# A two-way ConvLSTM scan: h split on GpSimd, tanh results in PSUM, three bank pairs, an earlier hand-over

### Which function is being tuned?

```python
# stage 1, per window of 64 nodes: 1x1 conv, nearest 9 of 64 nodes, edge features
h = gelu((concat([x_i, x_j - x_i]) @ ew.T + eb) * es + et)
x = fc2(max over the 9 neighbours of h) + x
# stage 2: for each direction, row after row
gates = conv1d(concat([x_row, h]), w_mid, width 3) + b
i, f, g, o = split(gates)
c = sigmoid(f) * c + sigmoid(i) * tanh(g)
h = sigmoid(o) * tanh(c)
# then
y = w_proj @ concat([hs_forward, hs_backward])
out = relu(batch_norm(y)) + x
```

### What was edited?

- The copy of h into `ht` moves from ScalarE to GpSimd, and the subtraction that forms the low part from VectorE to GpSimd (`h_parts`).
- tanh of i and f is written in place in its PSUM bank, tanh of the cell goes to the bank of g and o, and the product of i and g to the bank of i and f. Only tanh of g and o stays in SBUF.
- The gates rotate through three pairs of banks, and `x_part` no longer waits for the tanhs. ScalarE takes tanh(i, f) ahead of tanh(g, o) in each half-step. The first `h_part` of each direction leaves out the six matmuls of the high part, h being zero.
- Stage 1 takes the window rows in the order 0, 3, 2, 1. The scan's weights are loaded two turns earlier and are split within the last three turns, a mask of 0 and -1 (`rests`) standing in for the four transfers that moved the low parts. TensorE starts the scan's first `x_part` when the last gelu but one is done; the last group's fc2 and residual are put within steps 0 and 1.
- In stage 1's turns fc2 comes behind the third gather and `edges` ahead of it. The scan's loops are six steps long, and steps 14 to 31 are written out.

```diff
@@ -151,11 +151,8 @@
...
-            tif = a("tif", [P, 2, B * W], F32)
             tgo = a("tgo", [P, 2, B * W], F32)
             cu = a("cu", [P, 2, B * W], F32)
-            cv = a("cv", [P, 2, B * W], F32)
-            tc = a("tc", [P, 2, B * W], F32)
...
@@ -175,9 +172,14 @@
...
-        p_y = (p_edge[:, 0], p_edge[:, 1])
-        p_last = p_out
-        p_comb = p_keys
+        banks = ((pz[:, 0], pz[:, 1]), (pz[:, 2], pz[:, 3]), (p_edge[:, 0], p_edge[:, 1]))
+        def gate_banks(k, d):
+            return banks[(2 * k + d) % 3]
+        p_y = (p_keys[:, :], p_out[:, :])
+        p_last, p_comb = gate_banks(30, 1)
...
@@ -231,9 +233,13 @@
         def slots(first, g):
-            wr, p = g // PAIRS, g % PAIRS
+            wr, p = place(g)
             return xh[first:first + C, reg(wr * WS, 0, WS), 0:(W + 1) * B] \
                 .rearrange("c r (h n) -> c h r n", h=2)[:, :, :, reg(p * (W + 1), 1, W)]
+        def place(g):
+            return g // PAIRS * 3 % WROWS, g % PAIRS
...
@@ -625,9 +627,9 @@
                 on(1, edges_rest)
                 on(1, own)
                 gather(g, 1, b)
+                on(2, edges)
+                gather(g, 2, b)
                 on(-1, fc2)
-                gather(g, 2, b)
-                on(2, edges)
                 gather(g, 3, b)
                 on(4, keys)
...
-            def x_part(s, d, b, n=None):
-                if later(s):
-                    pe.wait_ge(S["tanh_if"], s * 2 + (d - 1))
+            def x_part(s, d, k, n=None):
                 if n is not None:
-                    pe.wait_ge(S[f"x_twin{d}{b}"], n * 32 + 32)
+                    pe.wait_ge(S[f"x_twin{d}{k % 2}"], n * 32 + 32)
                 for m in range(2):
-                    if m and later(s):
-                        pe.wait_ge(S["tanh_go"], s * 2 + (d - 1))
                     for t in range(TAPS):
                         rhs = xh[:, reg(row_of(s, d), 0, 1), t:t + (W + 1) * B] \
                             .rearrange("p o (b w) -> p (o b) w", w=W + 1)[:, :, 0:W]
-                        pe.matmul(pz[0:TOP, 2 * d + m, :], w_xh[:, 0, d, m, t], rhs, start=(t == 0), stop=False)
-            def h_part(s, d):
+                        pe.matmul(gate_banks(k, d)[m][0:TOP, :], w_xh[:, 0, d, m, t], rhs, start=(t == 0), stop=False)
+            def h_part(s, d, k):
                 if later(s):
                     pe.wait_ge(S["h_top"], s * 2 + (d - 1))
...
@@ -687,17 +684,17 @@
                 def moving(t, rows, k):
                     return t[rows, d, k:k + (W + 1) * B].rearrange("p (b w) -> p b w", w=W + 1)[:, :, 0:W]
-                for t in range(TAPS):
-                    for m, src in ((0, ht), (1, he)):
-                        rows = slice(HALF * m, HALF * m + C)
-                        pe.matmul(pz[0:TOP, 2 * d + m, :], w_e[rows, d, m, t], moving(src, rows, t),
-                                  start=False, stop=False)
                 if later(s):
+                    for t in range(TAPS):
+                        for m, src in ((0, ht), (1, he)):
+                            rows = slice(HALF * m, HALF * m + C)
+                            pe.matmul(gate_banks(k, d)[m][0:TOP, :], w_e[rows, d, m, t], moving(src, rows, t),
+                                      start=False, stop=False)
                     pe.wait_ge(S["h_lo"], s * 2 + (d - 1))
                 pe.wait_ge(S[f"x_third{d}"], s * 16 + 16)
                 for m in range(2):
                     for t in range(TAPS):
-                        mm = pe.matmul(pz[0:TOP, 2 * d + m, :], w_xh[:, 1, d, m, t], moving(ht, slice(0, P), t),
+                        mm = pe.matmul(gate_banks(k, d)[m][0:TOP, :], w_xh[:, 1, d, m, t], moving(ht, slice(0, P), t),
                                        start=False, stop=(t == TAPS - 1))
                     mm.then_inc(S["gates"], 1)
...
@@ -712,49 +709,40 @@
                                    start=True, stop=True)
                 mm.then_inc(S["y_mm"], 1)
-            def step(s, b, n=None):
-                h_part(s, 0)
-                x_part(s, 1, b, n)
-                h_part(s, 1)
-                if s + 1 < H:
-                    x_part(s + 1, 0, 1 - b)
-                if later(s, H // 2 + 2):
-                    project(s - (H // 2 + 2), b, (s - (H // 2 + 2)) // 2)
+            def step(s, k, n0=None, n1=None):
+                h_part(s, 0, k)
+                x_part(s, 1, k, n0)
+                h_part(s, 1, k)
+                if not isinstance(s, int) or s + 1 < H:
+                    x_part(s + 1, 0, k + 1, n1)
+                if later(s, H // 2 + 2) and isinstance(s, int):
+                    i = s - (H // 2 + 2)
+                    project(i, i % 2, i // 2)
...
+            pe.wait_ge(S["x1_split"], 2 * PAIRS)
+            pe.wait_ge(S["zeros_set"], 2)
+            pe.wait_ge(S["wl_split"], 2)
+            pe.wait_ge(S["gelus"], 4 * GROUPS - 1)
+            x_part(0, 0, 0, 0)
+            h_part(0, 0, 0)
             pe.wait_ge(S["gelus"], 4 * GROUPS)
-            pe.wait_ge(S["wl_split"], 4)
-            pe.wait_ge(S["wl_moved"], 64)
-            pe.wait_ge(S["zeros_set"], 2)
-            x_part(0, 0, 0, 0)
-            h_part(0, 0)
-            pe.wait_ge(S["x1_split"], GROUPS)
             x_part(0, 1, 0, 0)
-            h_part(0, 1)
+            h_part(0, 1, 0)
             x_part(1, 0, 1, 0)
-            with pe.Fori(0, H // 4 - 1) as j:
-                for b in range(2):
-                    s = j * 2 + (1 + b)
-                    h_part(s, 0)
-                    x_part(s, 1, 1 - b, j + b)
-                    h_part(s, 1)
-                    x_part(s + 1, 0, b, j + 1)
-            step(15, 1, 7)
-            step(16, 0)
-            step(17, 1)
-            pe.wait_ge(S["wp_ready"], 1)
-            step(18, 0)
-            step(19, 1)
-            with pe.Fori(1, H // 4 - 2) as j:
-                for b in range(2):
-                    s = j * 2 + (18 + b)
-                    h_part(s, 0)
-                    x_part(s, 1, b)
-                    h_part(s, 1)
-                    x_part(s + 1, 0, 1 - b)
-                    project(j * 2 + b, b, j)
-            step(30, 0)
-            step(31, 1)
+            fc2(GROUPS - 1, 1, GROUPS // 2 - 1)
+            pe.wait_ge(S["wl_split"], 3)
...
@@ -868,74 +858,60 @@
             self_gelu(0, 0, 0)
             turns(act, turn)
             x1_high(GROUPS - 2, 0, GROUPS // 2 - 1)
-            fc2_out(GROUPS - 1, 1, GROUPS // 2 - 1)
-            x1_high(GROUPS - 1, 1, GROUPS // 2 - 1)
-            def tanh_i_f(s, d):
+            def tanh_i_f(s, d, k):
                 act.wait_ge(S["gates"], s * 4 + (2 * d + 1))
-                if later(s):
-                    act.wait_ge(S["cell_parts"], s * 2 + (d - 1))
-                act.activation(tif[0:TOP, d], pz[0:TOP, 2 * d, :], ACT.Tanh).then_inc(S["tanh_if"], 1)
-            def tanh_g_o(s, d):
+                bank = gate_banks(k, d)[0][0:TOP, :]
+                act.activation(bank, bank, ACT.Tanh).then_inc(S["tanh_if"], 1)
+            def tanh_g_o(s, d, k):
                 act.wait_ge(S["gates"], s * 4 + (2 * d + 2))
                 if later(s):
                     act.wait_ge(S["h2_ready"], s * 2 + (d - 1))
-                act.activation(tgo[0:TOP, d], pz[0:TOP, 2 * d + 1, :], ACT.Tanh).then_inc(S["tanh_go"], 1)
-            def tanh_cell(s, d):
+                act.activation(tgo[0:TOP, d], gate_banks(k, d)[1][0:TOP, :], ACT.Tanh).then_inc(S["tanh_go"], 1)
+            def tanh_cell(s, d, k):
                 act.wait_ge(S["cells"], s * 2 + (d + 1))
-                act.activation(tc[HALF:TOP, d], c2[HALF:TOP, d], ACT.Tanh, scale=0.5).then_inc(S["tanh_c"], 1)
+                act.activation(gate_banks(k, d)[1][HALF:TOP, :], c2[HALF:TOP, d], ACT.Tanh, scale=0.5) \
+                    .then_inc(S["tanh_c"], 1)
...
-            def h_top(s, d):
-                act.wait_ge(S["h2_ready"], s * 2 + (d + 1))
-                act.activation(h_slots(ht, 0, d), h2[0:C, d].rearrange("p (b w) -> p b w", w=W), ACT.Copy) \
-                    .then_inc(S["h_top"], 1)
...
-            def step(s, b, projects=False):
+            def step(s, k):
                 for d in range(2):
                     prev = (s - 1, 1) if d == 0 else (s, 0)
                     more = later(s) if d == 0 else not isinstance(s, int) or s + 1 < H
-                    if more:
-                        h_top(*prev)
-                    tanh_g_o(s, d)
+                    tanh_i_f(s, d, k)
+                    tanh_g_o(s, d, k)
                     if more:
                         h_edge(*prev)
-                    tanh_cell(s, d)
-                    if d == 0:
-                        tanh_i_f(s, 1)
-                    elif not isinstance(s, int) or s + 1 < H:
-                        tanh_i_f(s + 1, 0)
-                    if d == 0 and projects:
-                        keep(s - (H // 2 + 3), 1 - b)
...
@@ -1052,20 +1032,38 @@
...
```

(185 more changed lines are left out.)

83 lines of the change are left out of this document (28 added, 55 removed).

### Where does the old version spend its time?

One profiled execution on the slowest core, in us unless ns is written; L12 is line 12 of the kernel. 1 busy time (PEld: TensorE's weight loads), 2 busy tenths in 40 slices (PEclk: granted clock), 3 DMA queues, 4 the chain that ended last, 5 costly groups with the idle time before them and its releaser, 6 DMA issues.

```text
span 699.0 us, 12676 instructions
## 1 busy us (share of the span) xinstructions
PE 596.8 (85%) x3384; PEld 341.3 (49%) x3384; DVE 545.6 (78%) x1030; ACT 467.0 (67%) x669; POOL 121.2 (17%) x106
## 2 busy tenths in 40 slices
PE   5966799999999999996864988888888999989880
PEld 1212555555555555553532555555555555555540
DVE  2668789999999999994874777777777778777775
ACT  3722468888888888884781666666666666766565
POOL 2620102222222222233537000000000000000000
PEclk9967699999999999997996999999999999999995
DMA  9847575566556656668512211111111222147525
GB/s 224 257 133 198 158 152 130 125 133 130 129 129 129 129 129 129 129 152 166 106 26 37 50 44 46 46 46 44 47 31 31 75 71 74 53 114 153 137 59 180
DMA packets 99228, 75.61 MB, mean 108 GB/s; under 512 B 51988, under 2 KB 81174, under 8 KB 98870
## 3 DMA queue, kind: packets, MB, share of 16 engines
q1 hardware_dynamic: 98438, 71.68, 44.0%
q10 hardware_dynamic: 768, 3.67, 2.1%
HBM read 48.56 MB, written 22.15 MB: 101 GB/s over the span
## 4 chain that ended last, share of the span: by engine, by line
PE 46%; ACT 17%; DVE 13%; issue 13%; DMA 6%; SPq 3%; ACTq 1%; DVEq 0%
PE pz L607 14%; PE pz L700 7%; PE pz L693 6%; PE p_out L615 4%; ACT he L895 3%; ACT tgo L886 3%; DMA y_d<-y 3%; ACT gel L826 3%; PE p_edge L568 3%; PE p_keys L555 2%; PE pz L679 2%; ACT selfg L820 2%; ACT tif L880 2%; PE p_edge L570 2%; DMA y_hl<-y_d 2%
## 5 line engine op out<-in xcount | busy, mean ns | idle before, releaser
L1153 DVE TENSOR_REDUCE hmax<-gel 96x128 f32<-96x1024 f32 x128 | 154.1, 1205 | 33.3 <-ACT gel L826 32.4
L826 ACT ACTIVATE gel<-pz 96x1024 f32<-96x1024 f32 x128 | 130.7, 1023 | 58.2 <-PE pz L607 56.7
L679 PE MATMUL pz<-xh,w_xh 128*112 (+1 forms) x384 | 102.9, 404 | 7.7 <-issue 7.7
L700 PE MATMUL pz<-ht,w_xh 128*112 128x512 f32 x384 | 107.2, 415 | 2.4 <-DMA ht<-xh 2.4
L890 ACT ACTIVATE tc<-c 48x512 f32<-48x512 f32 x64 | 40.2, 627 | 68.1 <-DVE c L1241 68.1
L679 PEld LDWEIGHTS pz<-xh,w_xh 128*112 128x112 f32 x384 | 68.2, 178 | 33.2 <-issue 9.4
L700 PEld LDWEIGHTS pz<-ht,w_xh 128*112 128x112 f32 x384 | 62.3, 175 | 43.1 <-issue 23.6
L1248 DVE SCALAR_TENSOR_TENSOR h<-tgo,tc 48x512 f32<-48x512 f32 x64 | 43.9, 687 | 49.4 <-ACT tc L890 49.4
L693 PE MATMUL pz<-ht,w_e 48*112 48x512 f32 x192 | 60.5, 422 | 23.5 <-ACT he L895 23.5
L1046 POOL TENSOR_TENSOR xh<-kl,xh 48x512 f32 (+1 forms) x32 | 38.6, 1208 | 175.1 <-DVE idx L1129 90.0
L1232 DVE SCALAR_TENSOR_TENSOR cu<-tif,c 48x512 f32<-48x512 f32 x64 | 44.1, 689 | 23.5 <-ACT tif L880 21.9
(11 more groups left out here) (124 smaller groups left out, 1023.3 us busy)
## 6 DMA issues: line engine op xcount, KB each, us to landing
ib<-idx_d SPq DMA_DIRECT2D x64, 256.0 KB, 4.4
y_d<-y SPq DMA_DIRECT2D x32, 192.0 KB, 3.2
y_hl<-y_d SPq DMA_DIRECT2D x32, 192.0 KB, 4.3
hist_d<-h SPq DMA_DIRECT2D x62, 96.0 KB, 1.9
hp<-hist_d SPq DMA_DIRECT2D x30, 192.0 KB, 2.6
kr<-xn_d SPq DMA_DIRECT2D x32, 98.0 KB
xn_d<-x_in SPq DMA_DIRECT2D x32, 96.0 KB, 2.1
kl<-xn_d SPq DMA_DIRECT2D x32, 96.0 KB
```

What stands on the lines that cost most here:

```text
L679: pe.matmul(pz[0:TOP, 2 * d + m, :], w_xh[:, 0, d, m, t], rhs, start=(t == 0), stop=False)
L700: mm = pe.matmul(pz[0:TOP, 2 * d + m, :], w_xh[:, 1, d, m, t], moving(ht, slice(0, P), t), start=False, stop=(t == TAPS - 1))
L826: act.activation(gel[:, t % 2], pz[0:O, 2 * (t % 2):2 * (t % 2) + 2, :], ACT.Gelu) \
L1153: dve.tensor_reduce(dst, gel[:, t % 2].rearrange("p w (r c k) -> p w r c k", r=WS, k=KN), AX_X, ALU.max).then_inc(S["maxed"], 1)
```

### How long did it take before?

| what | value |
|---|---|
| time, median of 3 runs | 699.86 us (699.62 to 704.42) |
| the profiled execution's own time, and its span | 700.8 us, 699.0 us |
| busy: TensorE, VectorE, ScalarE, GpSimd | 596.8, 545.6, 467.0, 121.2 us |
| TensorE busy from 440 to 480 us, and from 360 to 380 us | 35.74 of 40 us, 6.96 of 20 us |
| granted clock of TensorE in these two stretches | 1.00, 0.70 |
| last maximum of stage 1 (VectorE, L1153) starts | 365.60 us |
| first and last h of the scan (VectorE, L1248) start | 386.64 us, 676.64 us |
| same direction's h, step to step, about 460 us (462.56, 471.49) | 8.93 us |
| the same at about 605 us (604.42, 613.87) | 9.45 us |
| GpSimd tensor_tensor 48x512, L1046 and L1041, mean | 1188 to 1265 ns, 1390 ns |
| VectorE scalar_tensor_tensor 48x512 in the scan, mean | 678 to 689 ns |

### What was predicted before the run?

TensorE was taken as nearly full in the scan, with a loop through ScalarE setting the pace. 700 less 13 (scan steps), 10 (projecting steps), 12 (hand-over) and 2 (early stalls) gave 663 us, 8 times in 10 between 648 and 680.

### Did it help?

Change in run time: -3.8%.

The changed kernel takes 673.67 us (median of 4 runs, 670.43 to 680.05) against 700.11 us; the ratio is 0.9621, 95% interval 0.954 to 0.9701. That is 26.4 us faster, inside the predicted range, 11 us above the predicted 663. The profiled execution is the slowest of the four, 680.05 us with a span of 678.2, so its trace shows a gain of 20.8 us (699.0 less 678.2), not 26.4, and the losses it shows are likely larger than those of an execution near the median.

The account below looks back on a forecast made before the run.

Parts of the forecast that it names:

- Pace of the scan: Scan steps before the projecting ones: a step falls from 8.93 to 8.1 us, giving 13 us over 17 steps.
- the ring: Scan loop from gate products through ScalarE's copies and tanh to TensorE: half-step about 4.5 us, 4.05 without the h copy.
- Projecting steps: Last 14 scan steps, with projections: a step goes from 9.45 to about 8.7 us, giving 10 us.
- Steps 26 to 31: End of the scan: no term of their own, counted within the last 14 steps at 9.45 to about 8.7 us.
- Hand-over: From the last reduction to the scan's first h: h 15 us sooner, 3 to 4 us given back, net 12.
- Early stalls: First steps of the scan: fewer stalls there give 2 us more.
- The way to the other side: Scan: VectorE shuts GpSimd out despite PSUM operands, half-step 4.9 us, kernel about 715 us; slower by over 1%: 0.08.
- The third bank pair: Scan: by itself it releases little, since TensorE doesn't wait for banks before the change.

### Why the prediction came out right, and 11 us too low

**The main cause.** The kernel is 26.4 us faster chiefly because GpSimd takes the copy of h and its subtraction from ScalarE and VectorE, and can do so only because each of the cell's four VectorE instructions now has an operand in PSUM. With both undone the kernel took 696.36 us, with the PSUM placement alone 697.55, with GpSimd alone 712.39, with both 673.67 (another job; the kernel before took 700.83 and 700.11 in the two). So the pair brings 22 us (22.7 by these medians, 21.6 by the ratios to the kernel before in each job), the placement alone nothing, and GpSimd alone costs 16 us. The earlier hand-over with the three bank pairs and the rest of the change brings the other 4.5 us (700.83 to 696.36 in one job).

**Pace of the scan: right in its cause, lucky in its last digit.** I read that ScalarE's queue (copy of h, tanh of g and o, second copy) closed the ring, and that a step would fall from 8.93 to 8.1 us. It is 8.09 us. With the copy and the subtraction put back alone it is 8.94 again. But I had got the 8.1 from the path through GpSimd: 5.5 us from the gate products to the next h, and 2.6 from there to the use of the low part. That path is shorter. From the gate products at 438.42 it is 5.5 us to the end of h (443.96), but only 2.0 more to the end of GpSimd's subtraction (445.99), 7.6 in all, since GpSimd's copy took 0.60 us, not 1.0. What sets the pace now is TensorE (86.79 of 88 us busy), which needs 4.0 us for a half-step where I had 3.9; the low part waits 0.53 us for it. The two errors met at the same number. My sum was off as well: 17 steps at 0.83 us make 14, not the 13 I wrote. Steps 0 to 17 gained 12.3 us in this profile, early stalls included.

**Projecting steps: the term was too large.** I took them from 9.45 to 8.7 us, 10 us over 14 steps. They take 8.95: TensorE is full there too (busy 27.99 of 28 us from 560 to 588), two half-steps of 4.0 us and 1.0 for the projections, where my 8.7 left only 0.6 above the 8.1. Over steps 18 to 25 the kernel gained 3.7 us, where my 0.75 a step makes 6.

**Steps 26 to 31: the step that failed.** I carried the same gain of 0.75 us to the end, which makes over 4 us for these six steps. In the profile they lost 6.2 instead. The cause is in the transfer queue. SyncE issues a block of loads of residual rows in each of steps 26 to 29, and the small load of `ht` that the next half-step needs stands behind it. Before, the block cost 2.4 us over five steps, beside a TensorE with idle time. Now TensorE has none and the block is one load longer; TensorE waits up to 3.48 us (6.7 us in three waits) and after the longest runs at a granted clock of 0.50, and the five steps lose 10.7 us. With the loads taken out of the scan, the stretch from h of step 26 to the last h took 48.8 us instead of 59.5; with the same loads kept but placed behind the small ones it took 48.8 too, and the kernel 665.27 us, close to the 663 I had predicted. With the four added loads alone left out the stretch took 53.4 us and the kernel 667.85. Neither the added loads nor the lost idle time alone makes the whole loss: five steps lose 4.5 us with a full TensorE and the shorter block, 4.6 with the longer block and the split of h put back, 10.7 with both. The change's added load was in the diff, and my sum has no term for it. Placing the block differently is worth 8.4 us by the medians (673.67 to 665.27, two jobs), most of the 10.7 by which I was too low.

**Hand-over: right in sum.** I expected the first h 15 us sooner, with 3 to 4 us of that given back because the split of the weights falls into the last turns of stage 1: a net 12. It came 11.3 us sooner. VectorE's rows after show both parts:

```profile
366.12 1.21 DVE L1151 TENSOR_REDUCE hmax<-gel 96x128 f32<-96x1024 f32 x1
...
367.25 1.54 DVE L1174 TENSOR_TENSOR w_e<-wl_raw,wl_head 128x1344 fp32r<-128x1344 f32 x1
...
371.15 1.30 DVE L1143 TENSOR_TENSOR hmax<-hmax,selfg 96x512 f32<-96x512 f32 x1
...
375.38 0.69 DVE L1256 SCALAR_TENSOR_TENSOR h<-tgo,pz 48x512 f32<-48x512 f32 x1 [0.66 <-ACT pz L877]
```

The maximum L1143 closes the first stage; before, it was L1145, from 366.93 to 368.35. From its end (372.45) to the first h there are 2.9 us, where there were 18.3. But it starts 4.2 us later than before (366.93 to 371.15). The starts of this maximum, one a turn, separate the parts. The 25th of the 32 comes 2.8 us sooner (295.48 against 298.32). The four turns behind it, in which the weights are loaded, take 48.3 us against 43.9: one of them takes 23.1 us (295.48 to 318.57) where a turn takes 8.7, while the kernel before spent 16.6 at its own load (315.40 to 332.02). The last three turns, in which the weights are split, take 27.4 us against 24.7. So 2.7 us were given back where the split lies, a little less than my 3 to 4, and 4.4 where the load lies, for which I had no term. In the six other kernels with this hand-over the last three turns take 27.1 to 27.4 us and the four before them 45.7 to 47.4, and the first h starts between 371.45 and 373.88, so this profile drew a long load. And the hand-over's gain shrinks by the end where the scan hasn't become faster: with the split of h and the results in SBUF both put back it was 12.8 us at the first h and 4.5 in the time, most of the difference lost in steps 26 to 31 and in longer projecting steps.

**Early stalls: not in this profile.** I had added 2 us for fewer stalls in the first steps. From h of step 0 to h of step 3 it took 27.4 us, before 27.1: TensorE waited 2.51 us for ScalarE's copy of the first h, and ran the next 6.75 us at a granted clock of 0.50; six matmuls took 2.90 us. But in the three kernels that differ from the changed one only in the loads of residual rows and the fill of their pad rows, the same three steps took 25.9, 25.7 and 24.3 us, so the term is there in other executions.

**The way to the other side was real.** I named the mutual exclusion of VectorE and GpSimd, with 4.9 us for a half-step and about 715 us, should an operand in PSUM not avert it. With the operands back in SBUF the half-step took 4.80 us and the kernel 712.39. In the changed kernel GpSimd's instructions last 0.60 and 1.18 us and VectorE's four 0.69 to 0.70: the placement averts it wholly in the scan. In the first stage, where a maximum of VectorE has both operands in SBUF, it goes on: the maximum with `selfg` takes 1,221 ns on average, 787 before, as GpSimd's add now falls on it (243.63 us, 1.43 long, beside an add from 243.23 to 244.50). A turn took 8.65 us against 8.63 all the same.

**The third bank pair: right.** I wrote that it releases little by itself. With it, and the h split and the results put back, the steps took 8.97 us. Whether the PSUM placement could do with two pairs wasn't tried.

### What carries over to other kernels?

Work moved from the engine that closes a ring to an idle one pays by the ring's row in the trace, but look at which operands both engines then read from SBUF: here a shift to GpSimd is worth 22 us with one operand of each of the cell's VectorE instructions in PSUM and costs 16 us without. Once the ring is cut down to a full TensorE, every late transfer counts in full, so go through the transfer queue for each stretch of the kernel, and put the small load that is needed next ahead of the block that is needed last. A gain per step read in the middle of a loop should not be multiplied to its end before the steps with other transfers have been looked at.

### What did the runs show of the hardware?

- A GpSimd copy of 48x512 f32 into float32r took 0.60 us, half of the subtraction of that size (1.18).
- Beside GpSimd, a VectorE scalar_tensor_tensor with two SBUF operands took up to 1.56 us and GpSimd's copy 1.02, against 0.69 and 0.60; with one operand in PSUM neither was lengthened. An operand in PSUM cost VectorE next to nothing: 690 to 700 ns against 678 to 689.
- From 585 to 650 us the 33 KB loads landed 2.7 us after their issue in the median and 5.1 at most in the changed kernel, beside the residual loads; with those behind the scan it was 2.0 and at most 3.4. With the residual loads in two parts it was 2.9 and at most 4.9 us, and TensorE did not wait, since the small loads were issued sooner.
- After 3.48 us of waiting TensorE's group of six matmuls took 2.87 us instead of 1.68, at a granted clock of 0.50 instead of 1.00: 1.2 us on top of the wait. After a wait of 2.51 us at the first steps the clock was 0.50 too, for 6.75 us.
